# Four graph layers on one core: node work in units of 512 inside the gather passes, and one sum of 16 tiles a round in the third layer

### What does this kernel compute?

```python
# layer 1, attention by destination
e = leaky_relu(a_s[src] + a_d[dst], 0.2)
p = exp(e - segment_max(e, dst)[dst])
out = segment_sum(h[src] * p / (z[dst] + 1e-16), dst) + gat_bias + x @ skip_W + skip_b   # then layer norm
# layer 2: linear, batch norm over all nodes, leaky_relu, Wg, degree-scaled sum of rows over edges, log_softmax
# layer 3: K, Q, V per node; attention per edge with 8 heads; sum over dst; Wo, skip, layer norm, elu
# layer 4
W = ssp(edge_attr @ w1 + b1) @ w2 + b2, times a cutoff of edge_weight
agg = segment_sum(lin1(x)[src] * W, dst)
out = lin(ssp(lin2(agg)))
# between layers: x = layernorm(x + out)
```

### What does the change do?

For layers 1, 2 and 4 the node stage behind the pass is gone. The nodes fall into 13 units of 4 tiles (512 nodes), the last of 2. Unit u begins in round `first_round(u)` and does one of its 8 or 9 stages in each round that follows; what has not been done when the rounds end is done behind them. The first eleven units begin within the rounds, the last two behind them. Layer 2's linear product and its statistics belong to the units of layer 1. The flag for the narrow program now also asks that round i begins no more than 60 nodes short of node 62 i. In layer 3 the 16 tiles of a round make one sum, and its copy is transposed and added in the next round; layer 4 also makes one sum a round and adds it in the next.

```diff
+PACE, LAG = 62, 60
...
+                s.link(dve.scalar_tensor_tensor(span, iota_f[:, 0:NR], -float(PACE), bounds[:, 0:NR], ALU.mult, ALU.add))
+                s.link(dve.tensor_reduce(ahead, span, AX.X, ALU.min))
+                s.link(dve.scalar_tensor_tensor(nar, ahead, -float(LAG), nar, ALU.is_ge, ALU.mult))
...
+        def first_round(u):
+
+            r = -(-(KT * P * (u + 1) + LAG) // PACE) + 1
+            return r if r < NR else None
+
+        def due(i, stages):
+
+            return [(u, i - first_round(u)) for u in range(GROUPS4) if first_round(u) is not None and 0 <= i - first_round(u) < stages]
+
+        def left_over(narrow, stages):
+
+            if not narrow:
+                return [(u, k) for u in range(GROUPS4) for k in range(stages)]
+            begun = [u for u in range(GROUPS4) if first_round(u) is not None]
+            rest = [(u, k) for u in begun for k in range(stages) if first_round(u) + k >= NR]
+            return rest + [(u, k) for k in range(stages) for u in range(len(begun), GROUPS4)]
...
+                    def unit(u, k):
+                        def by_tile(weights):
+                            for j, t_ in enumerate(tiles_of(u)):
+                                m = nc.tensor.matmul(unit_ps(u)[:, j, :], xT[:, t_ * P:(t_ + 1) * P], weights, start=True, stop=True)
+                            return m
+
+                        if k == 0:
+                            r = first_round(u)
+                            pe.wait_ge(acc_step, 2 * r + 6 if narrow and r is not None else 2 * NR + 8 if narrow else T + 8)
+                            if 0 < u < GROUPS4 - 1:
+                                pe.wait_ge(lin_kept, u)
+                            for j, t_ in enumerate(tiles_of(u)):
+                                m = nc.tensor.transpose(unit_z(u)[:, j, :], acc2[0:Z0, 1, t_ * P:(t_ + 1) * P], ident[0:Z0, 0:Z0])
+                            m.then_inc(z_t, 1)
+                        if k == 1:
+                            pe.wait_ge(z_kept, u + 1)
+                            by_tile(WA[:, 0:P]).then_inc(h_mm, 1)
+                        if k == 2:
+                            pe.wait_ge(h_read, u + 1)
+                            for j, t_ in enumerate(tiles_of(u)):
+                                m = nc.tensor.transpose(unit_ps(u)[:, j, :], acc2[:, 0, t_ * P:(t_ + 1) * P], ident[:, :])
+                            m.then_inc(sum_t, 1)
+                        if k == 3:
+                            pe.wait_ge(sum_read, u + 1)
+                            by_tile(WA[:, P:2 * P]).then_inc(skip_mm, 1)
+                        if k == 6:
+                            pe.wait_ge(end_x, tiles_of(u)[-1] + 1)
+                            for j, t_ in enumerate(tiles_of(u)):
+                                m = nc.tensor.transpose(unit_ps(u)[:, j, :], xn[:, t_, :], ident[:, :])
+                            m.then_inc(end_xt, 1)
+                        if k == 7:
+                            pe.wait_ge(end_xc, u + 1)
+                            pe.wait_ge(end_ld, 144)
+                            nc.tensor.matmul(unit_row(u), Wlin, xT[:, columns_of(u)], start=True, stop=True).then_inc(lin_mm, 1)
...
                     def round_(j, i, par, last):
+                        if narrow:
+                            for u, k in due(i, STAGES):
+                                if k != 6:
+                                    unit(u, k)
...
+                        if k == 3:
+                            if u == 0:
+                                dve.wait_ge(end_ld, 144)
+                                e.link(dve.tensor_tensor(bsum, rb[:, 0, :], rb[:, 1, :], ALU.add))
+                            dve.wait_ge(skip_mm, u + 1)
+                            e.link(dve.tensor_tensor(t, t, unit_ps(u), ALU.add))
+                            dve.sem_inc(skip_read, 1)
+                            e.link(dve.tensor_tensor(t, t, bsum.unsqueeze(1).to_broadcast([P, nt, P]), ALU.add))
+                            stats()
+                        if k == 4:
+                            rstd(0)
+                            newton(dve, e, w["rstd"][:, at], w["var"][:, at], w["diff"][:, at])
+                            e.link(dve.tensor_scalar(w["shift"][:, at], w["mean2"][:, at], 0.5, None, ALU.mult))
+                            for t_ in tiles_of(u):
+                                tt = et[:, u % 2, t_ % KT, :]
+                                e.mark(dve.scalar_tensor_tensor(tt, tt, w["shift"][:, t_:t_ + 1], rb[:, 2, :], ALU.subtract, ALU.mult))
+                            e.settle()
+                            for t_ in tiles_of(u):
+                                tt = et[:, u % 2, t_ % KT, :]
+                                e.mark(dve.scalar_tensor_tensor(tt, tt, w["rstd"][:, t_:t_ + 1], rb[:, 3, :], ALU.mult, ALU.add))
+                            e.settle()
+                            if u == 0:
+                                dve.wait_ge(x_ready, 16)
+                            e.link(dve.tensor_tensor(t, t, xn[:, at, :], ALU.add))
+                            stats()
+                        if k == 5:
+                            rstd(1)
+                            scale_and_shift(dve, e, w, at)
+                            dve.sem_inc(end_scaled, 1)
+                        if k == 8:
+                            dve.wait_ge(lin_kept, u + 1)
+                            lo = u * KT * P
+                            e.mark(dve.bn_stats(out=node_st[:, u, :], in_=acc2[:, 0, lo:min(lo + KT * P, N)]))
...
+                for n in range(GROUPS4 + 1):
+                    if n < GROUPS4:
+                        x1 = acc2[:, 0, columns_of(n)]
+                        dve.wait_ge(shifted, n + 1)
+                        dve.scalar_tensor_tensor(x1, x1, 0.01, x1, ALU.mult, ALU.max).then_inc(bent, 1)
+                    if n:
+                        at = nodes_of(n - 1)
+                        dve.wait_ge(row_mm, n)
+                        dve.tensor_tensor(hkeep[:, at, :], group_ps(2 + (n - 1) % 2, n - 1), over(dinv[:, at], P, at.stop - at.start, P), ALU.mult).then_inc(row_kept, 1)
...
                             pe.wait_ge(acc_step, n * KT + 8)
-                        elif b % 2 == 0:
-                            pe.wait_ge(node_copied, 2 * i + b // 2)
+                        elif b == 0:
+                            pe.wait_ge(node_copied, i)
                             met(pe, i)
                         for k in range(KT):
                             o, row_ = oh[:, b, k, :], g[:, par, b * KT + k, P:KVW]
                             if narrow:
-                                m = nc.tensor.matmul(sums_ps, o, row_, start=b % 2 == 0 and k == 0, stop=b % 2 == 1 and k == KT - 1)
+                                m = nc.tensor.matmul(sums_ps, o, row_, start=b + k == 0, stop=b + k == SLOTS + KT - 2)
                             else:
                                 nc.tensor.matmul(PS[2][:, 0, k * P:(k + 1) * P], row_[:, 0:P], o, start=True, stop=True)
                                 m = nc.tensor.matmul(PS[2][0:H2, 1, k * P:(k + 1) * P], row_[:, P:P + H2], o, start=True, stop=True)
                         m.then_inc(agg, 1)

-                    def turn(i, h):
-                        pe.wait_ge(node_copied, 2 * i + h + 1)
-                        pe.wait_ge(acc_step, 2 * i + h + 7)
-                        nc.tensor.transpose(PS[2][:, h, 0:P], by_node[:, h, 0:P], ident[:, :])
-                        nc.tensor.transpose(PS[2][0:H2, h, P:2 * P], by_node[:, h, P:P + H2], ident[:, :]).then_inc(turned, 1)
+                    def turn(i, par):
+                        pe.wait_ge(node_copied, i + 1)
+                        pe.wait_ge(acc_step, i + 8)
+                        nc.tensor.transpose(PS[2][:, 0, 0:P], by_node[:, par, 0:P], ident[:, :])
+                        nc.tensor.transpose(PS[2][0:H2, 0, P:2 * P], by_node[:, par, P:P + H2], ident[:, :]).then_inc(turned, 1)
...
-                    def add_half(at, i, h):
-                        dve.wait_ge(turned, 2 * i + h + 1)
-                        dve.wait_ge(acc_step, 2 * i + h + 8)
+                    def add_round(i, par):
+                        first = first_node(dve, i * ROUND)
+                        at = acc2[:, :, bass.ds(first, P)]
+                        dve.wait_ge(turned, i + 1)
+                        dve.wait_ge(acc_step, i + 8)
                         dve.wait_ge(ref_kept, i + 1)
-                        part_ = PS[2][:, h, 0:2 * P].rearrange("p (a n) -> p a n", a=2)
-                        if h == 0:
-                            dve.scalar_tensor_tensor(at, at, fac, part_, ALU.mult, ALU.add).then_inc(acc_step, 1)
-                        else:
-                            dve.tensor_tensor(at, at, part_, ALU.add).then_inc(acc_step, 1)
+                        dve.scalar_tensor_tensor(at, at, fac[:, par:par + 1], PS[2][:, 0, 0:2 * P].rearrange("p (a n) -> p a n", a=2),
```

(164 more changed lines are left out.)

856 lines of the change are left out of this document (368 added, 488 removed).

### Where does the old version spend its time?

The page is one execution under the profiler, slowest core; times in us unless marked ns, Lnnn a source line. Parts: engine busy times, 40 slices in busy tenths (PEclk is TensorE's granted clock), DMA queues, the critical chain, the costliest instruction groups (busy, mean ns, idle before and its releaser), DMA issues. The chain is left out here.

```text
span 9025.8 us, 88124 instructions
## 1 busy us (share of the span) xinstructions
PE 5296.0 (59%) x27493; PEld 4295.5 (48%) x27493; DVE 4797.4 (53%) x10730; ACT 1743.0 (19%) x2681; POOL 6159.4 (68%) x6485
## 2 busy tenths in 40 slices
PE   4555555553244444444456666666656888887884
PEld 3454444443233333333335555555544555555553
DVE  5666666666522222222257777777775555555554
ACT  0000000001200000000030000000016555555553
POOL 5777777771177777777637777777745777777772
PEclk6666665666555555555577777777767788788786
DMA  5444333431133333333245555555522222222221
GB/s 175 112 116 112 112 111 113 115 112 26 31 79 75 75 77 75 76 76 77 60 126 163 164 164 165 163 165 162 165 85 69 73 74 74 73 73 73 74 73 34
DMA packets 391525, 906.28 MB, mean 100 GB/s; under 512 B 134486, under 2 KB 202897, under 8 KB 368209
## 3 DMA queue, kind: packets, MB, share of 16 engines
q0 software_dynamic: 232704, 538.22, 23.3%
q1 hardware_dynamic: 153458, 351.32, 12.9%
q10 hardware_dynamic: 4896, 11.01, 0.3%
HBM read 867.62 MB, written 32.45 MB: 100 GB/s over the span
## 5 line engine op out<-in xcount | busy, mean ns | idle before, releaser
L1647 POOL DMA_INDIRECT PM<-hgt_kv_table,src_idx x1616 | 1532.5, 948 | 655.7 <-issue 468.3
L634 POOL DMA_INDIRECT PM<-gat_table,src_idx x1616 | 1536.2, 951 | 546.1 <-issue 492.2
L2217 POOL DMA_INDIRECT TMP<-schnet_table,src_idx x1616 | 1538.7, 952 | 541.0 <-issue 490.0
L1178 POOL DMA_INDIRECT PM<-gcn_table,src_idx x1004 | 952.4, 949 | 306.1 <-issue 304.3
L1178 POOL DMA_INDIRECT TMP<-gcn_table,src_idx x612 | 578.9, 946 | 550.7 <-POOLq L1038 364.4
L1206 PE MATMUL ps<-TMP,PM 128*128 128x128 f32 x2008 | 516.0, 438 | 704.8 <-DMA PM<-gcn_table,src_idx 704.8
L1253 DVE TENSOR_TENSOR AC<-AC,ps 128x128 f32 x101 | 29.2, 289 | 1526.4 <-PE ps L1206 1526.4
L679 PE MATMUL ps<-PM 128*128 128x139 f32 x3232 | 779.7, 433 | 66.7 <-DVE PM L773 66.4
L1206 PEld LDWEIGHTS ps<-TMP,PM 128*128 128x128 f32 x2008 | 444.3, 326 | 766.1 <-DMA PM<-gcn_table,src_idx 627.9
L679 PEld LDWEIGHTS ps<-PM 128*128 128x128 f32 x3232 | 738.6, 326 | 73.1 <-DVE PM L773 72.7
L2244 PE MATMUL ps<-PM 128*128 128x128 f32 x3232 | 551.2, 325 | 335.4 <-issue 210.7
(11 more groups left out here) (386 smaller groups left out, 8790.3 us busy)
## 6 DMA issues: line engine op xcount, KB each, us to landing
PM<-local_dst_row SPq DMA_DIRECT2D x101, 1024.0 KB
PM<-local_dst_row SPq DMA_DIRECT2D x202, 512.0 KB, 3.9
PM<-in_attrT SPq DMA_DIRECT2D x101, 400.0 KB
xT<-in_rel_row SPq DMA_DIRECT2D x101, 384.0 KB, 4.7
PM<-gat_table,src_idx POOLq DMA_INDIRECT x1616
PM<-hgt_kv_table,src_idx POOLq DMA_INDIRECT x1616, 3.1
TMP<-schnet_table,src_idx POOLq DMA_INDIRECT x1616, 2.5
PM<-gcn_table,src_idx POOLq DMA_INDIRECT x1004, 2.5
```

The costliest lines, as they stand in the source:

```text
L634: pool.indirect_dma_start(out=g[:, par, t, 0:TAB0], out_offset=None, in_=tab0_d, in_offset=bass.IndirectOffsetOnAxis(ap=src_idx[:, i * ROU ...
L1178: pool.indirect_dma_start(out=g[n % DEEP][:, k, :], out_offset=None, in_=tab1_d, in_offset=bass.IndirectOffsetOnAxis(ap=src_idx[:, n * KT ...
L1647: pool.indirect_dma_start(out=g[:, par, t, 0:2 * P], out_offset=None, in_=kv_d, in_offset=bass.IndirectOffsetOnAxis(ap=src_idx[:, i * ROUN ...
L2217: pool.indirect_dma_start(out=g[:, b, k, :], out_offset=None, in_=tab3_d, in_offset=bass.IndirectOffsetOnAxis(ap=src_idx[:, (i * SLOTS + b ...
```

### How fast was the old version?

| | |
|---|---|
| time, median of 3 runs | 9010.18 us (9009.75 to 9013.16) |
| profiled execution: time / span | 9027.8 / 9025.8 us |
| GpSimd busy | 6159.4 us, 68% of the span, 6485 instructions |
| TensorE matmul busy | 5296.0 us, 59% |
| VectorE busy | 4797.4 us, 53% |
| ScalarE busy | 1743.0 us, 19% |
| granted TensorE clock, mean | 0.663 |

### Faster or slower?

Change in run time: -5.6%.

The changed kernel takes 8503.11 us (median of 4 runs, 8500.45 to 8504.84) against 9009.97 us before (4 runs, 9006.79 to 9013.16): ratio 0.9437, 95% interval 0.9421 to 0.9454, 506.9 us less. The profiled executions have spans of 8503.1 and 9025.8 us. The one of before lies some 16 us over its median, so the two traces differ by 522.7 us.

What follows compares the result with a forecast made beforehand. GpSimd's gathers were taken to bound the kernel where the change acts. From 9010 us, 447 for the gaps and 15 for layer 3's waits came off and 20 for the stages was added: 8568 us, range 8500 to 8650.

Steps and rivals of the forecast that it cites:

- The passes keep their length: Passes of layers 1, 2 and 4: stages mostly fit into waits, 5.8 us a round on VectorE, 8 us on ScalarE.
- The price of 20 us for the stages: In the passes: a unit's stage, estimated at 2 to 6 us, in most rounds costs 20 us in all.
- The rival that 1.6 us more in each of 303 rounds would eat the gain: Inside the passes: stages do not fit and hold the round's chain, about 9050 us; chance of slower 0.02.
- The three gaps: Behind passes 1, 2 and 4: from 364 to 115, 163 to 60, 155 to 60, saving 447 us.
- a drain of 30 us behind each pass: Behind passes 1, 2 and 4: the pass's drain stays, about 30 us.
- six tiles at 25 us: Behind passes 1, 2 and 4: six tiles of node work stay, about 25 us.
- 60 us for layer 1's statistics, products and store: Behind layer 1: batch statistics, products and store also stay, about 60 us.
- Layer 1's five chunks: Gap ahead of layer 2: 200 us of it are layer 1's five ten-tile chunks, 40 us each.
- 86 us were ascribed to layer 4's node stage: Behind the last gather: 86 us of the 155 us are layer 4's.
- The 15 us for layer 3's merged sum: Layer 3's pass: of GpSimd's 24 us of waits for sums, 15 us are saved.

### Why was the prediction right, and where its terms were off?

**The main cause.** The kernel is faster because GpSimd, whose 1616 gathers of about 1.25 us (0.95 busy and 0.30 issue) set the length of every pass, no longer stands idle while the other engines finish the nodes. Its idle stretches ahead of layers 2 and 3 and behind the last gather went from 364.4, 163.2 and 154.7 us to 91.7, 44.4 and 33.1, together 513.4 us, against 506.9 us between the medians (9009.97 and 8503.11; the profiled execution of before was slower than its median). With the same new code run behind the passes, one unit after the other, the kernel took 9224.9 us, 722 more than the changed kernel and 213 more than the one before. So the place of the work is what pays: the new code is not cheaper, as in that run VectorE was busy in the three stretches for 342 us after 357, TensorE for 302 after 243 and ScalarE for 342 after 201.

**The passes keep their length: right.** The prediction read from the trace that nearly all idle time of GpSimd inside a pass was its own issue, and from VectorE's wait of 5.8 us a round in layer 1 and ScalarE's of 8 us in layer 4 that one stage of a unit (the node work of 512 nodes, cut into 8 or 9 stages) would fit into most rounds. Pass 1 took 2029.8 us after 2028.6, pass 4 2027.0 after 2031.2. VectorE's wait fell to 3.7 us a round (186.3 us in 50 rounds) and ScalarE's to 7.3 us (366.3 us in 50 rounds); that is where the stages can have gone. With every second gather left out, where the slack is gone, the same units made pass 1 longer by 120.4 us and pass 4 by 60.0 us. So the room was real, and it is room of this balance only.

**The price of 20 us for the stages: too high.** It measured 1.2 us in pass 1 against the kernel before, 3.0 us against the run with the units behind the passes (2026.8 us), and at most 1 us in passes 2 and 4. The rival that 1.6 us more in each of 303 rounds would eat the gain needed passes that grow by 485 us.

**The three gaps: right in kind, the saving too small by 66 us.** The prediction left 115, 60 and 60 us; there remained 92, 44 and 33. It made them up of a drain of 30 us behind each pass, six tiles at 25 us, 60 us for layer 1's statistics, products and store, and 5 us more that it rounded up behind passes 2 and 4.

The drain was the largest error. It was put at 30 us from a window of 29 us behind pass 4. But the first node product of layer 4 began 14 us into that window. In the kernel before, where the last gather ended at 8871.1 us:

```profile
8885.22 4.57 PE L2352 MATMUL ps<-AC,WB 128*128 x8 [6.16 <-DVEq L2374]
```

and in the changed kernel behind pass 2, whose last gather ended at 4199.7 us, and behind pass 4, where it ended at 8470.0 us:

```profile
4206.27 1.11 PE L1348 MATMUL ps<-ident,AC 128*128 128x128 f32 x4 [0.49 <-DVE AC L1479]
8478.50 2.55 PE L2321 MATMUL ps<-AC,WB 128*128 128x512 f32 x4 [0.48 <-DVE AC L2413]
```

So the drains are 6.6 and 8.5 us there. Behind pass 1 it is 25.4 us, near the estimate: that layer's last sums run on TensorE until 2112.3 us, 25 us after its last gather. Together the drains are 40.5 us and not 90. The 60 us for what follows layer 1's units had no row behind them, and that part takes 33.0 us, with TensorE busy in half of it. The six tiles erred the other way: 33.2 us in layer 1, 37.8 in layer 2 with the next layer's tables, and 24.5 in layer 4, 95.5 us in place of 75.

Two readings of the windows were off without entering the sum. Layer 1's five chunks were taken as 40 us each, from a window of 200 us that lies inside their stage; they follow each other every 48.3 us. And 86 us were ascribed to layer 4's node stage, which runs from 8885 us to the end, 141 us.

**The 15 us for layer 3's merged sum: wrong, it is worth nothing.** The step was "Of the third layer's 24 us of waits I take 15": GpSimd's waits for sums in layer 3 were to go with one sum of 16 tiles a round. Those 24.1 us were 79 waits of 0.3 us at most, and 0.3 us stands ahead of every gather as GpSimd's own issue. With the half sums put back alone the kernel took 8504.0 us against 8503.1, its third pass 2019.8 us against 2020.1, and issue plus waits were 491.9 and 492.0 us. The name of a short stretch had changed, not its length.

**The sum.** 8568 us were forecast and 8503 measured: the gaps gave 66 us more and the price 20 us less, the merged sum 15 us less, and 6 us lie between the profiled stretches (513 us) and the medians (507 us). The range of 8500 to 8650 held it, but only 3 us above its low end. The price too high and the merged sum's gain that was not there nearly cancelled, which is luck; what moved the result to the edge was the remainders behind the passes.

**Do the parts lean on each other?** Not in the one place tried: with layer 4 alone as before the kernel took 8624.7 us, 121.5 more than the changed one, and the stretch behind the last gather accounts for 121.2 of them (154.3 us instead of 33.1).

### What carries over to other kernels?

Where one engine's stream sets the length of a stage, look for the stretches in which that engine issues nothing; work of the others that lies there is worth nearly its full length once it is started under the stream and fits there, even if cutting it up makes it dearer (here the cut-up code costs 213 us more than the old stages when it runs in sequence behind the passes, and saves 507 us inside them). The room is read from the waits of the other engines on that stream per round, and proved by thinning the stream out. A wait no longer than the engine's own issue time, 0.3 us here, was no loss, whatever name the profile gave it, and the drain of a pass is read to the first product of the next stage and not from a round window.

### What was not expected of the hardware?

The gathers' time hardly depends on what the other engines do: 945 to 952 ns at full gathers, in the kernel before in pass 2 with VectorE busy for 446 of 1900 us and in pass 3 with 1425 of 1900. The Trainium skill, page "GPSIMD Engine Reference", section "Specifications", says that GpSimd shares its interfaces to SBUF with VectorE, with contention when VectorE runs in a 2-port mode or reads two inputs from SBUF. In these gathers it does not show between the busiest and the idlest pass of VectorE: 946 ns in the changed kernel's pass 3 and 947 and 945 ns in its pass 2. It is no strong test, as the costliest VectorE instructions of pass 3 that have two inputs read one of them from PSUM. With half the gathers, where GpSimd waits for buffers, one in layer 4 took 991 and 1011 ns, while one in layer 1 stayed at 947; why is left open.

Table loads of ScalarE are over a third of the changed kernel's last 24.5 us. In them ScalarE switches tables seven times between Exp and Ln, 1283 ns each, 9.0 us together. The first two, from its timeline (start, duration):

```profile
8480.61 0.69 ACT L2359 ACTIVATE PM<-ps,cols 128x512 f32<-128x512 f32 x1 [23.86 <-PE ps L2321]
8481.32 1.28 ACT L2360 ACT_TABLE_LOAD   x1
8482.61 0.72 ACT L2360 ACTIVATE PM<-PM,cols 128x512 f32<-128x512 f32 x1
8483.35 1.28 ACT L2361 ACT_TABLE_LOAD   x1
8484.64 0.63 ACT L2361 ACTIVATE PM<-PM 128x512 f32<-128x512 f32 x1
```

The Trainium skill, page "ScalarE: Activation LUTs", section "What ACT_TABLE_LOAD costs", gives the load about 1283 ns, and the trace agrees; it adds a drain of about 1380 ns to each switch, which the trace does not show, as the activation starts 1.29 us after the load does (8481.32 to 8482.61) and the load 0.02 us after the activation ahead of it ends. The Trainium skill, in the same page's section "Table sets: the hidden batching unit", has Ln and Exp in one set, with a single load for both; in this kernel a load stands ahead of each change between them. Whether the loads can be saved was not tried.

With half the gathers in layer 4, the granted clock rose from 0.81 to 1.00 as TensorE's busy share rose from 83% to 91%. So that pass shrank further than its TensorE share in the full kernel had said.
